# Attention after a mixture of experts: batch-ahead loads, maxima turned on VectorE, and PV in blocks of two key tiles

**Profile.** One profiled execution on the slowest core, in us unless ns is written; L12 is line 12 of the kernel. 1 busy time (PEld: TensorE's weight loads), 2 busy tenths in 40 slices (PEclk: granted clock), 3 DMA queues, 4 the chain that ended last, 5 costly groups with the idle time before them and its releaser, 6 DMA issues.

```text
span 1706.7 us, 28417 instructions
## 1 busy us (share of the span) xinstructions
PE 1383.7 (81%) x8618; PEld 812.8 (48%) x8619; DVE 1035.2 (61%) x1560; ACT 868.0 (51%) x1168; POOL 781.8 (46%) x778
## 2 busy tenths in 40 slices
PE   4988872398888647999898898899898898898984
PEld 3766651388888623443343343344343443443432
DVE  6876552455545408776676676676676776666660
ACT  4444420355555303666565565566565566555662
POOL 2577775022222321365364463463562663652645
PEclk9998985599999857999999999999998999998996
DMA  4666543344444355454554454445435635535411
GB/s 176 236 242 237 207 164 129 124 145 149 158 148 149 125 136 213 148 201 150 176 196 162 174 184 177 175 146 215 173 140 173 221 136 202 186 123 199 175 47 53
DMA packets 119722, 284.59 MB, mean 167 GB/s; under 512 B 16768, under 2 KB 52736, under 8 KB 111424
## 3 DMA queue, kind: packets, MB, share of 16 engines
q1 hardware_dynamic: 101568, 230.75, 38.8%
q0 software_dynamic: 18048, 52.45, 8.8%
HBM read 152.98 MB, written 129.11 MB: 165 GB/s over the span
## 4 chain that ended last, share of the span: by engine, by line
PE 21%; POOL 15%; DMA 14%; SPq 6%; issue 4%; ACT 2%; DVE 2%; POOLq 0%; DVEq 0%; ACTq 0%; another core or an unknown queue 0%
POOL at_part L1349 8%; DMA out<-at_part 8%; PE at_ps_pv L1613 7%; PE at_ring L1599 5%; PE at_ps_work L699 5%; DMA at_stack<-at_top_part 5%; POOL at_yg L1339 4%; PE at_ring L1587 3%; SPq L1168 2%; ACT at_pt L1409 1%; DVE at_top L1449 1%; DMA scratch_stack<-at_qk_part 1%; SPq L1222 1%; POOL at_qk_part L1301 1%; SPq L1201 1%
## 5 line engine op out<-in xcount | busy, mean ns | idle before, releaser
L1449 DVE TENSOR_REDUCE at_top<-at_ring 128x2 f32<-128x1024 f32 x512 | 624.7, 1223 | 321.2 <-PE at_ring L1587 295.1
L1409 ACT ACTIVATE at_pt<-at_ring 128x1024 f32<-128x1024 f32 x512 | 522.8, 1027 | 344.3 <-PE at_ring L1599 313.7
L1599 PE MATMUL at_ring<-at_stack 58*128 58x512 f32 x1024 | 260.8, 507 | 58.4 <-DMA at_stack<-at_top_part 51.3
L1613 PE MATMUL at_ps_pv<-at_pt,at_vx 128*32 128x512 f32 x2048 | 284.0, 628 | 4.4 <-ACT at_pt L1409 4.2
L1587 PE MATMUL at_ring<-at_stack 56*128 56x512 f32 x1024 | 228.7, 443 | 57.0 <-ACT at_pt L1409 25.1
L1599 PEld LDWEIGHTS at_ring<-at_stack 58*128 58x128 f32 x1024 | 98.1, 188 | 292.6 <-issue 196.8
L1331 POOL DMA_INDIRECT at_yg<-scratch_y,at_stage x128 | 123.5, 965 | 208.9 <-ACT at_pt L1409 174.9
L803 POOL DMA_DIRECT2D scratch_y<-ex_y x72 | 52.4, 727 | 223.0 <-ACT ex_y L841 219.0
L1299 POOL CAST at_qk_part<-at_qk_raw 128x512 fp32r<-128x512 f32 x64 | 39.2, 612 | 251.1 <-ACT at_qk_raw L1381 226.3
L284 POOL DMA_INDIRECT scratch_xs<-fr_xn,fr_slot x128 | 126.4, 988 | 56.0 <-issue 35.9
L1587 PEld LDWEIGHTS at_ring<-at_stack 56*128 56x128 f32 x1024 | 102.1, 196 | 96.8 <-ACT at_pt L1409 54.2
(11 more groups left out here) (204 smaller groups left out, 2463.3 us busy)
## 6 DMA issues: line engine op xcount, KB each, us to landing
at_stack<-scratch_stack SPq DMA_DIRECT2D x64, 1024.0 KB, 6.3
scratch_stack<-at_qk_part SPq DMA_DIRECT2D x192, 256.0 KB, 2.6
ex_xg<-scratch_xs SPq DMA_DIRECT2D x144, 128.0 KB, 2.1
scratch_y<-ex_y POOLq DMA_DIRECT2D x72, 256.0 KB, 3.1
fr_x_in<-in_x SPq DMA_DIRECT2D x16, 512.0 KB
scratch_xp<-fr_xh SPq DMA_DIRECT2D x16, 512.0 KB
scratch_xp<-fr_xl SPq DMA_DIRECT2D x16, 512.0 KB
scratch_part<-fr_part SPq DMA_DIRECT2D x16, 512.0 KB
```

The costliest lines, as they stand in the source:

```text
L1409: nc.scalar.activation(pt[t][:, 2 * pair:2 * pair + 2, :], st_slot(c, j)[:], ACT.Exp, scale=float(HD) ** -0.5).then_inc(exp_ready, 1)
L1449: v.tensor_reduce(cols[:, :, TB * pair + t], slot[0][:], AX, ALU.max).then_inc(s_max, 1)
L1599: last = nc.tensor.matmul(slot[:, half, :], stack[1][r][rows, pl, t * P:(t + 1) * P], stack[0][r][rows, pl, :], start=True, stop=True)
L1613: last = nc.tensor.matmul(ps_pv[2 * HD * g:2 * HD * (g + 1), :], vx[c][:, t, G * q + g, :], pt[t][:, g, :], start=(t == 0), stop=(t == TB ...
```

**Old kernel.**

| | us |
|---|---|
| time, median of 3 | 1709.15 |
| profiled execution, its own time | 1708.7 |
| its span in the trace | 1706.7 |
| PE (TensorE) busy | 1383.7 (81%) |
| DVE (VectorE) busy | 1035.2 (61%) |
| ACT (ScalarE) busy | 868.0 (51%) |
| POOL (GpSimd) busy | 781.8 (46%) |

**Computes.**

```python
# x: 16 x 512 x 256, 16 heads of 16, blocks of 64 tokens, M = 8 blocks
xn = layernorm(x)
q, k, v = heads(xn @ qkv_w.T)
qb, kb = block_mean(q), block_mean(k)
c = einsum('bhmd,bhnd->bhmn', qb, kb) * SCALE
block_mask = (c >= top1(c)) | eye(M)
scores = where(repeat(block_mask, 64, 64), einsum('bhqd,bhkd->bhqk', q, k) * SCALE, -inf)
attn = (softmax(scores) @ v) @ proj_w.T + proj_b
out = x + attn + moe(xn)          # moe: 16 experts, the top 2 of each token, plus a shared expert
```

**Modification.**

`WORK` is laid out anew without the four `top` items. The maxima are split by VectorE as they are (128 tokens on the partitions) and turned by VectorE's own transpose, which works in squares of 32 x 32; each set goes out in eight DMAs with 128 B runs instead of two with 512 B rows. `xh` and `xl` get three buffers, and the loads of x, the mask store and the row loads move to other places in SyncE's order. GpSimd weighs and sums the gathered rows in another order, one sum at a time between splits and gathers, and adds x and the bias to `yg` instead of to `part`. PV of two key tiles is made at every fourth step.

```diff
@@ phase_attention
-    WORK = ((1, "qk", 0), (2, "top", 0), (3, "qk", 1), (5, "o", 0), (7, "turn", 0), (9, "turn", 1), (10, "top", 1),
-            (11, "qk", 2), (13, "o", 1), (15, "qk", 3), (17, "final", 0), (18, "top", 2), (19, "final", 1), (21, "o", 2),
-            (23, "v", 0), (25, "v", 1), (26, "top", 3), (29, "o", 3))
+    TOPS = 16 * 2 * (P // 32)
+    WORK = ((1, "qk", 0), (2, "o", 0), (3, "qk", 1), (6, "turn", 0), (7, "turn", 1), (10, "qk", 2), (11, "o", 1),
+            (14, "qk", 3), (18, "final", 0), (19, "o", 2), (22, "final", 1), (26, "v", 0), (27, "o", 3), (30, "v", 1))
...
-        xh, xl = sb("xh", [P, KD, N], F32R), sb("xl", [P, KD, N], F32R)
+        xh = [sb(f"xh{i}", [P, KD, N], F32R) for i in range(RING)]
+        xl = [sb(f"xl{i}", [P, KD, N], F32R) for i in range(RING)]
-        top_part = [sb(f"top_part{i}", [G * TB, 2, P], F32R) for i in range(2)]
+        top_part = [sb(f"top_part{i}", [P, 2, G * TB], F32R) for i in range(2)]
+        top_turned = [sb(f"top_turned{i}", [P, 2 * G * TB]) for i in range(2)]
...
@@ SyncE
             def top_rows(b, c, q):
                 ready = val(Q * b + q + 1)
-                sp.wait_ge(top_low, ready)
+                sp.wait_ge(turned, ready)
                 pairs = slice((q % 2) * 2, (q % 2) * 2 + 2)
                 for x in range(2):
-                    sp.dma_start(f32(stack[0][group(c, q)][TOP0 + x::64, pairs, :]).rearrange("e r n -> e (r n)"),
-                                 f32(top_part[q % 2][:, x, :])).then_inc(top_here[q % 2], 16)
+                    for a in range(P // 32):
+                        rows = 32 * a + G * TB * x
+                        sp.dma_start(f32(stack[0][group(c, q)][TOP0 + x::64, pairs, :]).rearrange(
+                            "e r (t a n) -> e (r t) a n", t=TB, a=P // 32)[:, :, a],
+                            top_turned[q % 2][rows:rows + G * TB]).then_inc(top_here[q % 2], 16)
...
             def body(b, c, first=False, last=False):
                 d = (c + 1) % 3
+                counts = mask_counts(b + 2)
                 top_rows(b, c, 1)
                 if not last:
-                    store_mask(b + 1, d)
                     store_qk(b + 1, d, 0)
                     store_qk(b + 1, d, 1)
                     load_stack(b + 1, d, 0)
+                if not isinstance(b, int) or b + 2 < B:
+                    load_x(b + 2, (c + 2) % 3)
                 top_rows(b, c, 2)
...
                     load_stack(b + 1, d, 1)
                 if not first:
                     store_out(b - 1)
-                    load_part(b)
+                load_part(b)
+                if not last:
+                    load_rows(b + 1)
                 if not isinstance(b, int) or b + 2 < B:
-                    load_x(b + 2)
+                    store_mask(b + 2, (c + 2) % 3, counts)
                 if not last:
                     top_rows(b + 1, d, 0)
@@ GpSimd
             def body(b, c, first=False, last=False):
+                if not first:
+                    weigh_y(b - 1, 1)
                 if not last:
-                    widen(b + 1)
                     split(b + 1, 0)
+                if not first:
+                    add_y(b - 1, 1)
+                if not last:
                     split(b + 1, 1)
                 if not first:
+                    add_y(b - 1, 0)
                     split_on(b - 1, 0)
+                stage_rows(b)
+                gather_y(b, 0, 0, 8)
+                if not first:
                     split_on(b - 1, 1)
-                    add_y(b - 1)
+                gather_y(b, 0, 1, 11)
                 if not last:
                     split(b + 1, 2)
+                gather_y(b, 0, 2, 14)
+                gather_y(b, 0, 3, 15)
+                if not last:
                     split(b + 1, 3)
-                gather_y(b)
+                weigh_y(b, 0)
+                add_x(b)
+                gather_y(b, 1, 0, 20)
+                if not isinstance(b, int) or b + 2 < B:
+                    widen(b + 2)
+                for t in range(1, TB):
+                    gather_y(b, 1, t, 20 + 3 * t)
@@ VectorE: turn_top replaces take_top, and follows the eighth maximum of each group
+            def turn_top(u, q, past_use):
+                i = q % 2
+                dve.wait_ge(s_max, HALF * u + HALF)
+                if past(u, 2):
+                    dve.wait_ge(turned, u - 1)
+                v.tensor_copy(top_part[i][:, 0, :], top[i][:]).then_inc(top_high, 1)
+                dve.wait_ge(top_high, u + 1)
+                v.tensor_tensor(top_part[i][:, 1, :], top[i][:], f32(top_part[i][:, 0, :]), ALU.subtract).then_inc(top_low, 1)
+                if past_use is not None:
+                    dve.wait_ge(top_here[i], past_use)
+                dve.wait_ge(top_low, u + 1)
+                v.transpose(top_turned[i][:], f32(top_part[i][:]).rearrange("p x c -> p (x c)")).then_inc(turned, 1)
@@ TensorE
-            def top_by_query(u, q):
-                pe.wait_ge(s_max, HALF * u + HALF)
-                nc.tensor.transpose(ps_work[0:G * TB, 0:P], top[q % 2][:], keep["ident"][:]).then_inc(top_in_psum, 1)
...
-                    if j % 2 == 0 and j % HALF:
-                        pv(b, c, q, j % HALF // 2 - 1)
-                    elif j % 2 == 0 and q:
-                        pv(b, c, q - 1, TB - 1)
-                    elif j % 2 == 0 and not first:
-                        pv(b - 1, (c - 1) % 3, Q - 1, TB - 1)
+                    for t in range(2):
+                        if j % HALF == HALF // 2:
+                            pv(b, c, q, t)
+                        elif j % HALF == 0 and q:
+                            pv(b, c, q - 1, TB // 2 + t)
+                        elif j % HALF == 0 and not first:
+                            pv(b - 1, (c - 1) % 3, Q - 1, TB // 2 + t)
```

More of the change, by code:

```diff
@@ L1093, in phase_attention @@
         s_in_psum, s_max = sem("s_in_psum"), sem("s_max")
-        top_in_psum, top_high, top_low = sem("top_in_psum"), sem("top_high"), sem("top_low")
+        top_high, top_low, turned = sem("top_high"), sem("top_low"), sem("turned")
         top_here = [sem(f"top_here{i}") for i in range(2)]
@@ L1101, in phase_attention @@
         fin_in_psum, fin_ready = sem("fin_in_psum"), sem("fin_ready")
-        staged, y_here, added = sem("staged"), sem("y_here"), sem("added")
+        staged, added = sem("staged"), sem("added")
+        y_here = [sem(f"y_here{j}") for j in range(2)]
         part_here, out_stored, bias_here = sem("part_here"), sem("out_stored"), sem("bias_here")
-        begun, widened = sem("begun"), sem("widened")
+        rows_here = sem("rows_here")
+        begun, widened, widened_first = sem("begun"), sem("widened"), sem("widened_first")
         mask_out = [sem(f"mask_out{g}") for g in range(KD)]
@@ L1126, in present @@
             return not (first and (name in ("turn", "final") or (name, which) == ("o", 0))
-                        or last and (name in ("qk", "v") or (name, which) == ("top", Q - 1)))
+                        or last and name in ("qk", "v"))
         def at(j, first, last):
@@ L1145, in val, with load_x @@
                 return x if isinstance(x, int) else sp.snap(x)
-            def load_x(b):
-                here, used = val(b), val(2 * b)
+            def load_x(b, c):
+                here, earlier, used = val(b), val(32 * b), val(2 * b - 2 * (RING - 1))
                 if past(b, 1):
+                    sp.wait_ge(x_here, earlier)
+                if past(b, RING):
                     sp.wait_ge(v_in_psum, used)
                 for x, into in enumerate((xh, xl)):
-                    sp.dma_start(f32(into[:]), dram["xp"][bass.ds(here, 1), x].rearrange("o p k n -> (o p) k n")
+                    sp.dma_start(f32(into[c][:]), dram["xp"][bass.ds(here, 1), x].rearrange("o p k n -> (o p) k n")
                                  ).then_inc(x_here, 16)
@@ L1168, in store_qk, with mask_counts, store_mask @@
                     sp.dma_start(slot(s, r, x), rows).then_inc(qk_out[g], 16)
-            def store_mask(b, c):
-                ready = val(b + 1)
-                sp.wait_ge(widened, ready)
+            def mask_counts(b):
+                return val(b), val(32 * b - 32), val(32 * b)
+            def store_mask(b, c, counts):
                 for g in range(KD):
-                    loaded = val(32 * b if g else 32 * b - 32)
                     if past(b, 2 - g):
-                        sp.wait_ge(stack_here[1 - g], loaded)
+                        sp.wait_ge(stack_here[1 - g], counts[1 + g])
+                    if g == 0:
+                        if past(b, 1):
+                            sp.wait_ge(widened, counts[0])
+                        else:
+                            sp.wait_ge(widened_first, 1)
                     for e in range(2):
@@ L1213, in load_part, with load_rows @@
                 sp.dma_start(part[:], one(part_tok[bass.ds(here, 1)])).then_inc(part_here, 16)
```

(93 more changed lines are left out.)

9 lines of the change are left out of this document (5 added, 4 removed).

**Outcome.** The kernel now needs 2.6% less time.

The changed kernel takes 1663.07 us (1657.41 to 1666.53, four runs) beside 1707.24 us before: a ratio of 0.9738, 95% interval [0.9704, 0.9772], 44 us less. The forecast was 1615 us, 94 us less than the 1709.15 us known then. The profiled execution took 1657.41 us, its span is 1655.8 us, and TensorE is busy for 80% of it.

What follows compares the result with a forecast made beforehand. TensorE was taken to bound the attention phase. Gains of 9.5 us less 3 us given back make 6.5 us a batch, 98 us over 15 batches: 1612 us, rounded to 1615, between 1580 and 1675.

Steps and rivals of the forecast that it cites:

- The late wait: Late in each batch's attention phase, TensorE waits for the maxima's rows, issued behind the output's store and landing behind large loads.
- this wait's size: Of 6.1 us missing busy time in two late stretches, 5 us a batch gained, plus 1.5 us from the clock.
- The empty steps: Attention phase: ten steps of 32 with neither PV nor other work, where there were two; gives back 3 us a batch.
- The work taken from TensorE: TensorE's turns of the maxima go, 2 us a batch, and doubled PV saves some 1 us of shape changes.
- The turns: Turns of the maxima on TensorE go: 4 x 0.28 us of product and about as much waiting, 2 us a batch.
- fewer changes of shape: On TensorE, PV of two key tiles at once saves one change of shape in two, some 1 us a batch.
- the lost clock: TensorE's granted clock sinks to 0.87 late in the batch; winning it back was put at 1.5 us a batch.
- the doubled PV block: PV of two key tiles together on TensorE saves one change of shape in two, some 1 us by estimate.
- The eight small DMAs a set: SyncE issues 24 more small DMAs a batch at 0.53 us each, 13 us, mostly off the path.
- The other side: Rows' issues again stand behind the output's store and come late; 1.5 us more per batch, about 1732 us; slower: chance 0.08.

**Why the prediction had the direction right and the size wrong.**

The direction and the two mechanisms were named, but the forecast of 1615 us (1580 to 1675) was a gain of 94 us where 44 came. It took 6.5 us off a batch of some 65 us; the batch fell by 2.2 us, from 65.3 to 63.1. Waits below are those of TensorE from 900 to 1400 us of the trace, some eight batches.

**The late wait goes: the mechanism was right, and it is the main cause of the gain.** The prediction said that TensorE waits late in each batch for the maxima's rows, which SyncE issues only behind the output's store and behind the loads. This wait was 28.1 us in 500 before, and after the change the trace names none. Shown by itself: the old kernel with nothing but the rows' issue moved ahead of the loads of part, row input and x took 1665.25 us beside 1707.46, 42 of the change's 44 us. The changed kernel does it another way: its rows still stand behind the output's store, two loads and the mask's store, but the x loads no longer stand there, and SyncE waits 21.0 us in 500 for the store where it waited 56.3. Which of its parts did that was not run apart.

**The step that failed most: this wait's size, 5 us a batch and 1.5 us more from the clock.** Removed alone, it gave 2.7 us a batch with the clock's share in it, not 6.5, and that is most of what was missing. The prediction took the busy time that two late stretches lack against the fullest one (2.7 + 3.3 us, 6.0 in sum and not the 6.1 written) and put it down to one wait. The wait itself was 3.7 us a batch. And when it was gone, other waits grew by 17 us in 500, some 2 us a batch: for ScalarE's exponential from 10.5 to 15.8, for the loads of x from nothing to 5.3, and without a named releaser from 8.0 to 14.5.

**The empty steps, "0.4 us for eight more such steps", 3 us a batch: too small.** In each step TensorE makes a pair of transposed scores for ScalarE's exponential and a pair of plain scores for VectorE's maximum, in a ring of three PSUM tiles. The layout leaves ten of 32 steps with neither PV nor other work. Behind each, the next scores wait for the exponential, 1.03 us long, that still reads their ring tile, while TensorE has only two pairs of products to make beside it; the wait is about 0.65 to 0.7 us. The sum of these waits rose from 10.5 to 46.4 us in 500, or from 1.4 to 5.9 us a batch: 4.5 more, not 3. That is 1.5 us a batch of what was missing (0.6 of it is the rise already named above). It is also the largest wait left: with PV of one key tile on even steps and all fourteen work items on odd ones, two empty steps instead of ten, the changed kernel took 1606.40 us instead of 1663.07, and the sum of these waits was 5.7 us.

**The work taken from TensorE: right in kind, too large.** The turns, fewer changes of shape and the lost clock were put at 2 + 1 + 1.5 = 4.5 us a batch (the 1.5 of the clock stand in the 6.5 above too). TensorE's busy time fell from 57.9 to 55.0 us a batch, 2.9. The products of the turns were 8.3 us in 500, 1.1 a batch, and the waits around the turned maxima 7.0, another 0.9: together the 2 us of the forecast. The mean granted clock from 700 to 1500 us rose from 0.95 to 0.99, by estimate 5 us a batch less at the lower level, worth 2.5 us at most. The 1 us for the doubled PV block was worked out from no row. Where nothing else disturbs it (the changed kernel without its split of the maxima), doubling took 1.8 us of busy time from a batch and added 1.5 us of idle time: 1654.42 us beside 1659.06, no clear gain. In the old layout, with the rows moved ahead, doubling alone cost 37 us (1702.47 beside 1665.25), part of it by a lower clock.

**What the sum left out: VectorE's split behind GpSimd.** The split of the maxima into two parts, a cast and a subtraction, had read PSUM and took 0.28 us an instruction. The prediction moved it to SBUF without a new price. There it took 0.58 and 0.34 us on average and up to 1.91, and without it the changed kernel took 1654.42 us: some 9 us. The same delay cost 60 us (1719.37 beside 1659.06) once PV of one key tile at a time no longer covered it: TensorE stood still for 2.5 us, and its granted clock went from 1.00 to 0.50 for the next 5 us or more. The Trainium skill, "SBUF — State Buffer", section "Who interferes with whom", says that a VectorE instruction with two SBUF inputs contends with a GpSimd instruction that reads SBUF, and that the order of issue decides who blocks. By that rule the trace agrees, here with single PV: the subtraction started at 1020.05 us, 0.10 us behind GpSimd's product of 1019.95, and they ended at 1021.87 and 1021.85; alone it takes 0.17 us.

**What the sum also left out: the end.** Behind the last batch GpSimd has fewer sums left, which gave some 8 us of the 44 (30.0 us from the last exponential to the end before, 21.4 after). So the batches themselves gave about 31 to 36 us where 98 were forecast. And that the parts other than the late wait came out near their forecast, 2 + 1 - 3 = 0 us a batch, is luck: beside the old kernel with only the rows moved, the changed kernel's batch is 0.5 us longer, and the shorter end makes up for it.

**The eight small DMAs a set: right.** SyncE's 24 more issues a batch were put off the path, and with the layout of the change the trace names no wait of TensorE for a row. With the empty steps filled, at 58.7 us a batch, such waits begin to show: 6.7 us in 500.

**The other side, 1732 us by the rows coming late again,** did not come; no wait is named for them.

**What to carry to other kernels.**

A stretch that is less busy than the best one is not the price of one wait: take the wait's own sum over many rounds (3.7 us a batch here, not 6.1), and expect part of it to move to the next wait in line. When a ring of three tiles feeds two readers, look at the work between two uses of a tile, step by step: in this kernel each step that carried nothing else left the matmul engine waiting for the reader (0.65 us), and one long item to a step was 57 us better than two on one and none on the next. Look early for a small transfer that stands behind large loads in one queue: moving its issue ahead of them was one line and 42 us. An operand moved from PSUM to SBUF needs a new price where GpSimd runs beside.

**What the runs showed of the hardware.**

VectorE's small instructions change their time by what they read, while GpSimd works. After the change, 700 to 1500 us (minimum, median and maximum in ns):

```profile
L1512 DVE CAST at_top_part<-at_top x51: 174/826/1144, 708.3 to 1496.4; 128x16 fp32r<-128x16 f32 x51
L1514 DVE TENSOR_TENSOR at_top_part<-at_top,at_top_part x51: 174/176/1907, 708.5 to 1497.4; 128x16 fp32r<-128x16 f32 x51
L1519 DVE STREAM_TRANSPOSE at_top_turned<-at_top_part x51: 211/212/215, 708.8 to 1499.4; 128x32 f32<-128x32 f32 x51
```

The cast and the subtraction, SBUF to SBUF, spread over factors of 6.6 and 11; the transpose, also from SBUF, doesn't move, though in ten of the 51 cases GpSimd was in an elementwise instruction at the same time. The same cast and subtraction out of PSUM, before the change (1130 to 1400 us), didn't either, with a cast or an elementwise instruction of GpSimd beside 24 of the 32:

```profile
L1458 DVE CAST at_top_part<-at_ps_work x16: 269/278/279, 1142.8 to 1385.3; 16x128 fp32r<-16x128 f32 x16
L1460 DVE TENSOR_TENSOR at_top_part<-at_ps_work,at_top_part x16: 278/278/279, 1143.1 to 1385.6; 16x128 fp32r<-16x128 f32 x16
```

A pause of TensorE can cost more than itself. With PV of one key tile at a time, once a batch, TensorE stood still for 2.49 us (1020.95 to 1023.44 us). Its granted clock was 1.00 up to 1023 us, 0.50 from 1024 to 1029, and 1.00 again from 1031: of the two levels, 2.4 and 1.2 GHz, the lower. The products in between ran at nearly half speed (1.93 us for 1.06, 2.93 for 1.68). Not every wait does this. With ten waits of about 0.65 us a batch and no split of the maxima, the mean granted clock from 700 to 1500 us was 1.00; with the late wait for the rows, 3 to 7 us in most batches, it was 0.95.
